# GpSimd's order within a job: even sum of the rotation, normalisation, odd sum, with a signal for each half

## The edit

GpSimd's step becomes: even sum, normalisation, odd sum, then the powers and the expert sums, in all groups alike. The even sum waits for a new semaphore that VectorE raises after product 1, the third of its four multiplications; the odd sum waits for all four. Each half raises its own `add_done`, and SyncE (in the first jobs ScalarE, which copies some halves) moves each half on its own signal. VectorE reuses a `prod` buffer after the odd sum.

```diff
-        add_done = sem("add_done")
+        sin_done = sem("sin_done")
+        add_done = [sem(f"add_done{eo}") for eo in range(2)]
...
-                    sp.wait_ge(add_done, m + 1)
                     for eo in range(2):
+                        sp.wait_ge(add_done[eo], m + 1)
                         if not copied_first(m, eo):
                             for dst, src in moves(i, eo):
                                 sp.dma_start(dst, src).then_inc(moved[i], 16)
...
-                starting = isinstance(g, int) and g < 1
-                if inside(n) and not starting:
+                m = n + LEAD_ROPE
+                i = (u + LEAD_ROPE) % JOBS
+                if inside(m):
+
+                    r, q = i % 2, i % ROPED
+                    before = (i - ROPED) % JOBS
+                    groups = g + 2 if ROPED <= i < LEAD_ROPE else g + 1
+                    wait(pool, moved[before], placed(before, groups))
...
+                    pool.wait_ge(sin_done, m + 1)
+                    pool.tensor_tensor(roped[:, q, 0, :], prod[:, r, 0, :], prod[:, r, 1, :], ALU.subtract
+                                       ).then_inc(add_done[0], 1)
+                if inside(n):
                     normalize(n, u % 2)
+                if inside(m):
+                    pool.wait_ge(rope_done, 2 * (m + 1))
+                    pool.tensor_tensor(roped[:, q, 1, :], prod[:, r, 2, :], prod[:, r, 3, :], ALU.add
+                                       ).then_inc(add_done[1], 1)
                 if pair(g, u, AT_R1):
                     rstd1(*pair(g, u, AT_R1))
                 if pair(g, u, AT_R2):
                     rstd2(*pair(g, u, AT_R2))
-                m = n + LEAD_ROPE
-                if inside(m):
...
-                    pool.wait_ge(rope_done, 2 * (m + 1))
-                    pool.tensor_tensor(roped[:, q, 0, :], prod[:, r, 0, :], prod[:, r, 1, :], ALU.subtract)
-                    pool.tensor_tensor(roped[:, q, 1, :], prod[:, r, 2, :], prod[:, r, 3, :], ALU.add
-                                       ).then_inc(add_done, 1)
-                if inside(n) and starting:
-                    normalize(n, u % 2)
...
-                        act.wait_ge(add_done, m + 1)
+                        act.wait_ge(add_done[eo], m + 1)
...
-                    wait(dve, add_done, m - 1)
+                    wait(dve, add_done[1], m - 1)
...
+                    if k == 1:
+                        last.then_inc(sin_done, 1)
                 last.then_inc(rope_done, 1)
```

More of the change, by code:

```diff
@@ L463, in step @@
                         [P, TILES, DIM]), ALU.add).then_inc(xres_biased, 1)
-                starting = isinstance(g, int) and g < 1
-                if inside(n) and not starting:
+                m = n + LEAD_ROPE
[5 more added lines that the diff above has]
+                    wait(pool, moved[before], placed(before, groups))
+                    for eo in range(2):
+                        if copied_first(m - ROPED, eo):
+                            pool.wait_ge(moved_first, COPIED_FIRST.index((m - ROPED, eo)) + 1)
+                    pool.wait_ge(sin_done, m + 1)
+                    pool.tensor_tensor(roped[:, q, 0, :], prod[:, r, 0, :], prod[:, r, 1, :], ALU.subtract
+                                       ).then_inc(add_done[0], 1)
+                if inside(n):
                     normalize(n, u % 2)
+                if inside(m):
+                    pool.wait_ge(rope_done, 2 * (m + 1))
+                    pool.tensor_tensor(roped[:, q, 1, :], prod[:, r, 2, :], prod[:, r, 3, :], ALU.add
+                                       ).then_inc(add_done[1], 1)
                 if pair(g, u, AT_R1):
```

## What the kernel has to compute

```python
def rope(x):
    xp = x.reshape(*x.shape[:-1], d // 2, 2)
    x_rot = jnp.stack((-xp[..., 1], xp[..., 0]), axis=-1).reshape(x.shape)
    return x * cos + x_rot * sin
...
q, k = (rope(q), rope(k))
...
scores = jnp.einsum('bhid,bhjd->bhij', q_s, k_s) * scale
scores = jnp.where(allowed, scores, jnp.finfo(scores.dtype).min)
attn = jax.nn.softmax(scores, axis=-1)
out = jnp.einsum('bhij,bhjd->bhid', attn, v_s)
...
x = L0_attn_seq                                             # (4, 1024, 128)
x = _layernorm(x + _L0_attn_ref(x, ...), axis=-1)           # 16 heads of 64
x = _layernorm(x + _L0_ffn_ref(x, ...), axis=-1)            # softmax gate >= 0.1, 8 experts of 128x128
```

## Where the time went without the edit

| | before |
|---|---|
| median of 3 | 582.56 us (582.41 to 585.0) |
| profiled execution | 581.74 us, span 579.9 us |
| granted TensorE clock, mean | 0.98 |
| busy PE / DVE / ACT / POOL | 518.5 / 401.2 / 381.4 / 365.9 us |
| sums of the rotation on POOL, L484 and L485 | 83.5 and 84.4 us, 64 each |
| normalisation on POOL, L416 | 66.8 us in 64, 141.2 us idle before it, for DVE's rden |
| chain that ended last, by engine | PE 53%, DVE 13%, ACT 12%, issue 7%, POOL 6%, DMA 4%, SyncE's queue 3% |

### One profiled run, no edit

The page is one execution under the profiler, slowest core; times in us unless marked ns, Lnnn a source line. Parts: engine busy times, 40 slices in busy tenths (PEclk is TensorE's granted clock), DMA queues, the critical chain, the costliest instruction groups (busy, mean ns, idle before and its releaser), DMA issues.

```text
span 579.9 us, 15713 instructions
## 1 busy us (share of the span) xinstructions
PE 518.5 (89%) x5168; PEld 412.5 (71%) x5168; DVE 401.2 (69%) x950; ACT 381.4 (66%) x1644; POOL 365.9 (63%) x458
## 2 busy tenths in 40 slices
PE   0767888999999999999999999999999999989872
PEld 0535666768888878787787878787887888767661
DVE  4954588756777767776868677686866677654476
ACT  6386766777767766866677666776676767656310
POOL 4544656575658666757767576856777575755434
PEclk9997999999999999999999999999999999999987
DMA  7041633224232423332342413342323423130000
GB/s 210 0 118 38 150 85 84 64 71 106 67 83 74 105 70 83 89 93 62 81 99 68 113 45 76 97 108 52 96 69 81 99 59 95 47 94 10 12 1 27
DMA packets 99624, 44.70 MB, mean 77 GB/s; under 512 B 72224, under 2 KB 91296, under 8 KB 99584
## 3 DMA queue, kind: packets, MB, share of 16 engines
q1 hardware_dynamic: 99584, 44.20, 30.3%
HBM read 9.83 MB, written 2.10 MB: 21 GB/s over the span
## 4 chain that ended last, share of the span: by engine, by line
PE 53%; DVE 13%; ACT 12%; issue 7%; POOL 6%; DMA 4%; SPq 3%; POOLq 0%; DVEq 0%; ACTq 0%
PE ps_s L1068 9%; ACT prob L570 6%; PE ps_o L1039 5%; PE ps_p L1029 5%; PE ps_qk L969 4%; DVE prod L813 4%; PE ps_t L1014 4%; PE ps_qk L971 3%; PE ps_qk L970 3%; DVE x L699 3%; SPq L378 2%; PE ps_qk L1000 2%; ACT values L590 2%; DMA x_in<-in_x 2%; PE ps_s L1063 2%
## 5 line engine op out<-in xcount | busy, mean ns | idle before, releaser
L813 DVE TENSOR_TENSOR prod<-ps_qk,angle 128x512 f32<-128x512 f32 x248 | 155.8, 679 | 10.5 <-PE ps_qk L971 8.6
L570 ACT ACTIVATE prob<-ps_s,neg_max 128x80 f32<-128x80 f32 x512 | 160.3, 356 | 2.0 <-DVE neg_max L833 2.0
L416 POOL TENSOR_TENSOR prob_seg<-prob,rden 128x512 f32<-128x512 f32 x64 | 66.8, 1043 | 141.2 <-DVE rden L872 141.2
L570 ACT ACTIVATION_READ_ACCUMULATOR prob<-ps_s,neg_max 128x1 f32 x512 | 121.0, 236 | 0.0
L590 ACT COPY values<-ps_v 64x256 f32<-64x256 f32 x256 | 94.0, 367 | 40.1 <-PE ps_v L957 36.7
L833 DVE TENSOR_REDUCE neg_max<-ps_s 128x8 f32<-128x640 f32 x64 | 52.5, 821 | 84.2 <-PE ps_s L1068 84.2
L484 POOL TENSOR_TENSOR roped<-prod 128x512 f32<-128x512 f32 x64 | 83.5, 1304 | 33.2 <-DVE prod L813 32.9
L517 ACT COPY probT_seg<-ps_t 128x512 f32<-128x512 f32 x64 | 37.5, 586 | 101.6 <-PE ps_v L1018 101.4
L1068 PE MATMUL ps_s<-kbd,qT 128*64 128x160 f32 x1024 | 84.8, 308 | 0.0
L485 POOL TENSOR_TENSOR roped<-prod 128x512 f32<-128x512 f32 x64 | 84.4, 1319 | 0.0
L1068 PEld LDWEIGHTS ps_s<-kbd,qT 128*64 128x64 f32 x1024 | 65.5, 138 | 13.8 <-issue 13.6
(11 more groups left out here) (119 smaller groups left out, 942.0 us busy)
## 6 DMA issues: line engine op xcount, KB each, us to landing
kbd<-roped SPq DMA_DIRECT2D x252, 64.0 KB, 2.1
qT<-roped SPq DMA_DIRECT2D x120, 128.0 KB, 2.3
x_in<-in_x SPq DMA_DIRECT2D x8, 256.0 KB, 2.9
x_res<-in_x SPq DMA_DIRECT2D x8, 256.0 KB, 2.8
out_dram<-r_x SPq DMA_DIRECT2D x16, 128.0 KB, 1.9
angle<-in_cos SPq DMA_DIRECT2D x16, 64.0 KB, 2.4
angle<-in_sin SPq DMA_DIRECT2D x16, 64.0 KB, 2.4
qT<-in_wqk SPq DMA_DIRECT2D x2, 256.0 KB, 5.4
```

The lines of the kernel that those rows point to most:

```text
L570: last = nc.scalar.activation(prob[:, r, i, :], score[:, i // 4, i % 4, :], ACT.Exp, bias=neg_max[:, r, i:i + 1], accum_out=den[:, r, i:i ...
L813: last = nc.vector.tensor_tensor(prod[:, r, k, :].rearrange("p (t q) -> p t q", q=P), bank[:, part, :].rearrange("p (t q) -> p t q", q=P), ...
```

## A guess before measuring

TensorE was taken to set the pace between about 110 and 500 us, 89% busy. The terms 1.0 + 1.5 + 1.0 + 1.8 gave about 5.3 us, so 577.3 us, range 573.0 to 581.5.

## On the chip

Run time went down by 2.5%.

| | before | after |
|---|---|---|
| median | 582.93 us (582.41 to 585.0, 4 runs) | 569.14 us (567.15 to 569.32, 4 runs) |
| ratio | | 0.9749, 95% interval 0.9717 to 0.9782 |
| profiled execution | 581.74 us, span 579.9 us | 569.32 us, span 567.5 us |
| busy PE / DVE / ACT / POOL | 518.5 / 401.2 / 381.4 / 365.9 us | 517.0 / 391.4 / 382.1 / 364.1 us |
| granted TensorE clock, mean | 0.98 | 0.969 |

It is faster by 13.8 us, more than twice the 5.3 us forecast and outside the range. One engine's busy time changed by much: VectorE's fell by 9.8 us, with the same 950 instructions. Its dearest line did not move (L813, 155.8 us in both kernels); the 32 layer-norm instructions of L699 add up to 20.8 us before and 12.5 after.

What follows compares the result with a forecast made beforehand.

Steps and rivals of the forecast that it cites:

- The layer-norm pair: VectorE's 1.45 us pair beside the second sum: that sum will be over, so some 2.4 us prod waits go; 1.0 us.
- The first group: Normalisation there stands behind both sums; with the odd sum after it, about 1 us of the waits on the chain goes.
- The earlier load of x_in: Next group's load on SyncE's queue starts 2 us sooner, ending ScalarE's wait and most of TensorE's on z; 1.5 us.
- The last moves of qT: They cost TensorE 2.1 us; with half of them issued early most of that goes, put at 1.8 us.
- The normalisation later by up to 0.5 us: Jobs where VectorE goes straight from products to reciprocal; 0.9 us or more of slack before its transposes, so no cost.
- The way to lose: Even sum stretches beside VectorE's last product; normalisation misses its slack in seven groups: about 586 us; chance of slower 0.09.

## Looking back

### Why the prediction was right in direction and wrong in size

The main cause: VectorE stood behind GpSimd. Before, GpSimd ran both sums of the rotation back to back, 2.5 us at a stretch, behind the normalisation, and VectorE's layer-norm pair (L699, two tensor_scalars at the steps u = 2 and u = 5 of a group's eight) came due in the second one: from the third group on it mostly took 1.46 us instead of 0.6, ahead of the products that TensorE's experts wait for. The new order moves one sum ahead of the normalisation, and the pair is free at u = 5 (0.6 us) and held shorter at u = 2 (0.82). With the new order in those two steps alone the kernel took 577.86 us, against 583.29 before; with GpSimd untouched and the pair moved behind the first products it took 577.08; the same move in the changed kernel gave nothing that can be told (568.32 against 569.14). That is 5.4 to 6.1 of the 13.8 us, the largest part. The same two sums held VectorE's splits of the weights in the first group: with the old order put back there alone the kernel took 571.53 us, 2.4 more than the change; the normalisation's place behind both sums has a part in that.

Point by point:

- *The layer-norm pair, put at 1.0 us.* This is the term that was mis-sized most: freeing the pair alone was worth 5.4 us by the new order in its two steps and 6.1 us by moving it on VectorE. In the traces the third to seventh group gained 5.7 us with the change, 4.1 and 4.3 with the pair alone freed. The step that failed: the hold was seen, but priced by TensorE's waits on the products, 2.4 us in ten. The pair lost 0.86 us each time; at u = 5, 0.62 of it was passed on from this job to the next, and TensorE's records showed only some 0.24 of that as a wait. The rest lies in later and longer matmul records of the same job.
- *The first group, put at 1.0 us for a normalisation that no longer stands behind both sums.* The size came, 1.0 us from job 3 to 4, but the order is not its only source: with the old order put back in the first group 0.6 us of it were left. Left out were VectorE's splits of the weights, held by the same two sums: 16.1 us before, 12.6 after, 16.5 with the old order. VectorE's reciprocal stands behind the splits, and the normalisation waited for it in three of four jobs. Jobs 4 to 8 gained 2.4 us, and 0.5 with the old order. The prediction had named the stretched sums of this group, but only as a danger to GpSimd; the mirror of it, VectorE stretched by the sums, was not asked.
- *The earlier load of x_in, put at 1.5 us.* The load did come some 2.5 us earlier in its group (4.6 us after the job's neg_max before, 2.1 after, from the fourth group on), and ScalarE's waits for it (3.7 us) went, as did TensorE's on z. The time did not: 0.03 us from u = 0 to u = 2. GpSimd's xn, the normalised x_in, comes earlier too and meets the other layer-norm pair, L791, which takes 1.31 us instead of 0.57. Where the even sum had to wait for all four products, xn came later, L791 took 0.57, and 0.4 us a group appeared from u = 1 to u = 2 (568.26 us in all).
- *The last moves of qT, put at 1.8 us.* Right in size: TensorE's 2.1 us wait is gone, and the last group gained 2.1. With both halves moved together only 0.9 us of the wait came back, and the kernel took 570.64 us; the rest of the wait did not hang on moving one half early.
- *The normalisation later by up to 0.5 us, at no cost.* Nearly right: TensorE's waits on it behind the first group are 1.2 us against 0.7, the 0.5 more in the last group.
- *The way to lose, a stretched even sum beside VectorE's last product.* It did not happen: the even sum took 1286 ns on average (at most 1302), 1304 before, and the products 680 against 679.

The Trainium skill's page "SBUF — State Buffer", section "Who interferes with whom", has the rule: a VectorE instruction in a mode that uses both of its SBUF port pairs (tensor_scalar, copy and cast can be) contends with GpSimd, and so does one with two SBUF inputs when GpSimd's instruction reads SBUF; of the first kind it says "Whoever issues first gets the shared pair for the whole instruction; the other **fully blocks** (not throttle)." The trace agrees: what was held ended only behind the sum. The pair ended at 274.58 us, a third of a microsecond after the sum (272.98 + 1.27 = 274.25), and an eight-column cast took 1.23 us and ended at 82.11, right behind the sum's 82.09, where it takes 0.16 alone. The same section says that a VectorE instruction with at most one SBUF input, outside those modes, does not contend with GpSimd. The trace agrees: the products, whose other operand is in PSUM, took 655 to 693 ns in both kernels.

What stays open: the pair (5.4 to 6.1 us), the first group's order (2.4) and the separate moves (1.5, 570.64 against 569.14) add up to some 10 of the 13.8 us, if they add at all, and no run isolated the rest. In it are part of the second group's 1.7 us, of which the pair's first hold (1.55 us before, 0.6 after) explains another part, and the 0.23 us from u = 4 to u = 5, where VectorE's statistics L779 no longer wait for the expert sums (6.5 us in 13 waits before, 2.8 in 3 after); freeing the pair alone left these 0.23 us as they were. The two traces differ by 12.4 us and not 13.8, since the profiled execution before was 1.2 us under its median and the one after 0.2 over.

### What to carry to other kernels

Before pricing a change of GpSimd's order, list VectorE's copies, casts, tensor_scalars and two-operand SBUF instructions that fall beside GpSimd's long ones, and compare the shortest and longest time of the same form: L699 took 333 to 1297 ns, and that spread told more of the gain than any wait did. Then look where each long GpSimd instruction will lie after the change: one collision here (L699 with a sum, 0.86 us) was traded for a cheaper one (L791 with xn, 0.74 us), and that ate the gain of the earlier x_in load. In the first group two sums in a row held VectorE's splits to 16.1 us; with GpSimd's idle time and its normalisation between the sums they took 12.6.

### What the runs showed of the hardware that was not expected

- A hold shows up as busy time of the engine that is held, not as idle: the 32 layer-norm instructions of L699 add up to 20.8 us before and 12.5 after, with the same work.
- Length has little to do with what an instruction pays: the split's cast of 8 columns and its difference of 1024 columns each lost about 1 us (1.23 against 0.16, 2.20 against 1.23).
- Releasing the even sum one product earlier bought nothing: without it the trace gained 1.2 us more over the third to seventh group, since GpSimd's next instructions then missed VectorE's.
